# Cross-attention kernel: queries and keys as two 12-bit parts in float32r in place of three bf16 parts, banks assigned by the order, searches in pairs

**Trace summary.** The page is one execution under the profiler, slowest core; times in us unless marked ns, Lnnn a source line. Parts: engine busy times, 40 slices in busy tenths (PEclk is TensorE's granted clock), DMA queues, the critical chain, the costliest instruction groups (busy, mean ns, idle before and its releaser), DMA issues. The chain is left out here.

```text
span 2689.5 us, 44675 instructions
## 1 busy us (share of the span) xinstructions
PE 2528.8 (94%) x16892; PEld 827.7 (31%) x16892; DVE 2016.4 (75%) x3628; ACT 1684.8 (63%) x1869; POOL 377.4 (14%) x577
## 2 busy tenths in 40 slices
PE   5999999999999999999999999998999999999995
PEld 2232222222222222332432332332222222333334
DVE  5878889999999888668568558567876799575711
ACT  2255577767777677667557557664756466666671
POOL 3001020010010101012012012022112112020201
PEclk8789999999999999999999999999999899999998
DMA  4234232221122232122122122122222222121100
GB/s 151 59 97 137 66 101 66 55 58 54 55 65 49 54 82 56 32 59 65 25 63 60 25 66 72 35 89 75 83 82 65 69 84 61 34 63 35 34 10 16
DMA packets 201996, 168.62 MB, mean 63 GB/s; under 512 B 57222, under 2 KB 190598, under 8 KB 201782
## 3 DMA queue, kind: packets, MB, share of 16 engines
q1 hardware_dynamic: 200304, 164.09, 22.2%
q10 hardware_dynamic: 1478, 1.67, 0.2%
HBM read 120.57 MB, written 35.26 MB: 58 GB/s over the span
## 5 line engine op out<-in xcount | busy, mean ns | idle before, releaser
L1101 DVE TENSOR_REDUCE mx<-ps 128x1 f32<-128x512 f32 (+1 forms) x2880 | 1788.3, 677 | 289.0 <-PE ps L846 274.8
L1023 ACT ACTIVATE E<-ps 128x1024 f32<-128x1024 f32 (+1 forms) x1440 | 1420.1, 1022 | 557.7 <-PE ps L830 538.9
L830 PE MATMUL ps<-Q,K 64*128 64x512 bf16 (+2 forms) x5760 | 1079.8, 382 | 38.1 <-ACT E L1023 18.4
L846 PE MATMUL ps<-K,Q 64*128 64x512 bf16 (+1 forms) x3072 | 973.1, 375 | 39.7 <-DVE mx L1101 27.2
L896 PE MATMUL ps<-E,V 128*17 128x512 f32 (+1 forms) x5760 | 764.1, 602 | 27.4 <-ACT E L1023 21.5
L830 PEld LDWEIGHTS ps<-Q,K 64*128 64x128 bf16 (+2 forms) x5760 | 299.8, 95 | 821.9 <-ACT E L1023 390.0
L846 PEld LDWEIGHTS ps<-K,Q 64*128 64x128 bf16 x3072 | 257.3, 94 | 467.1 <-DVE mx L1101 330.3
L896 PEld LDWEIGHTS ps<-E,V 128*17 128x17 f32 (+1 forms) x5760 | 96.0, 95 | 272.0 <-issue 192.6
L1277 POOL CAST mp<-nm 128x16 bf16<-128x16 f32 x64 | 16.5, 257 | 987.8 <-DVE nm L1108 925.0
L964 PE MATMUL ps<-hT,ff 128*128 128x256 f32 x512 | 147.6, 424 | 1.5 <-ACT hT L1054 1.5
L974 PE MATMUL ps<-ff,hid 128*128 128x256 f32 x512 | 139.8, 401 | 3.3 <-ACT hid L1080 3.3
(11 more groups left out here) (86 smaller groups left out, 1066.4 us busy)
## 6 DMA issues: line engine op xcount, KB each, us to landing
K<-k_parts SPq DMA_DIRECT2D x1056, 64.0 KB, 2.0
Q<-q_parts SPq DMA_DIRECT2D x384, 64.0 KB, 2.0
q_parts<-parts SPq DMA_DIRECT2D x124, 128.0 KB
k_parts<-parts SPq DMA_DIRECT2D x108, 128.0 KB
aT<-O SPq DMA_DIRECT2D x256, 32.0 KB
inverse<-inverses SPq DMA_DIRECT2D x128, 64.0 KB
xs<-in_x SPq DMA_DIRECT2D x4, 512.0 KB, 10.3
Q<-mrow ACTq DMA_DIRECT2D x128, 6.0 KB
```

Of the source, the lines that this page charges most:

```text
L830: return eng.matmul(ps[0:u.KW[s], sbank(n) + half, :], K[p0:p0 + rows_, slot, part, p, at:at + u.KW[s]], Q[p0:p0 + rows_, v % N_QUERIES, p ...
L846: last = eng.matmul(ps[:, bank, i * u.KBW[kb]:(i + 1) * u.KBW[kb]], Q[p0:p0 + P // 2, v % N_QUERIES, 0, hd // 2, qt * P:(qt + 1) * P], K[p ...
L1023: eng.activation(E[0:u.KW[s], gs % N_EXP, 2 * p:2 * p + 2, :], ps[0:u.KW[s], sbank(n):sbank(n) + 2, :], ACT.Exp, scale=SCALE).then_inc(s_s ...
L1101: eng.tensor_reduce(to, of, AX.X, ALU.max).then_inc(s_rfree, 1)
```

**Timings so far.**

- time, median of 3 runs: 2686.68 us (2675.51 to 2686.93)
- profiled execution: its time, its span: 2691.36 us, 2689.5 us
- TensorE (PE) busy: 2528.8 us, 94%
- TensorE weight loads (PEld) busy: 827.7 us, 31%
- VectorE (DVE) busy: 2016.4 us, 75%
- ScalarE (ACT) busy: 1684.8 us, 63%
- GpSimd (POOL) busy: 377.4 us, 14%
- mean granted TensorE clock: 0.968
- score matmuls (L830): 5760, 1079.8 us busy
- search matmuls (L846): 3072, 973.1 us busy
- search reductions (L1101, VectorE): 2880, 1788.3 us busy
- exponentials (L1023, ScalarE): 1440, 1420.1 us busy
- value matmuls (L896): 5760, 764.1 us busy

**Computes.**

```python
# for each of 4 attentions: q, k, v = projections of a normalised x (or of the context)
scores = einsum('bhqd,bhkd->bhqk', qh, kh) / sqrt(16)
w = softmax(scores, axis=-1)
ctx = einsum('bhqk,bhkd->bhqd', w, vh)
# attention 0: 2048 queries x 2048 keys; attention 1: 2048 x 1601 keys of the context
# attentions 2 and 3: two halves of 1024 queries, each x 1024 keys
# then an output projection; after attentions 1 and 3 an MLP 256 -> 1024 -> 256
```

**Modification.** Each of query and key is kept as an upper part (the value with its low 12 bits masked off) and a lower part (the rest), both float32 that TensorE reads as float32r. A score is one matmul of 50 rows (upper x upper, upper x lower, lower x upper, and two rows for the maximum) where it was two, of 64 and 35 rows; a search has 48 rows where it had 64. The maximum is split into two parts on VectorE, where GpSimd and VectorE made three; the split of the projections loses its third part and its step on GpSimd. A load is two DMAs where it was six. The order model has new lengths, banks are given by the order to the one that comes free first, lone searches are put in pairs where it can be, and a second search stands behind the last score matmul of its piece.

```diff
-Q_STORED, Q_FIRST = (0, 1, 2, 0), (0, 0, 2)
-K_STORED, K_FIRST = (0, 1, 0, 2), (0, 1, 2)
-KM = 3
-MC = 5
+UPPER, LOWER = 0, 1
+Q_ROWS = UPPER, UPPER, LOWER
+K_ROWS = UPPER, LOWER, UPPER
+KQ = len(Q_ROWS) * DK
+KM = 2
+MASK = -4096
...
-ON_PE = {"S": 0.43, "F": 0.215, "W": 0.87, "FLIP": 0.3, "TR": 0.65, "QK": 0.87, "V": 0.87, "OP": 0.87, "FC1": 0.87, "FC2": 0.87, "MV": 2.4,
+ON_PE = {"S": 0.215, "F": 0.215, "W": 0.89, "FLIP": 0.25, "TR": 0.45, "QK": 0.86, "V": 0.86, "OP": 0.86, "FC1": 0.86, "FC2": 0.86, "MV": 2.4,
...
-ON_DVE = {"F": 0.63, "V": 0.42, "OP": 0.42, "FC2": 0.42, "MV": 0.4, "MG": 1.4, "MAX": 0.25, "INVERT": 0.25, "LN": 2.3, "SPLIT": 2.9}
-ON_POOL = {"LN": 6.3, "MAX": 1.6, "SPLIT": 2.4, "DIVIDE": 1.3, "PRE": 2.4}
-SWITCH = 0.09
+ON_DVE = {"F": 0.63, "V": 0.42, "OP": 0.42, "FC2": 0.42, "MV": 0.4, "MG": 1.4, "MAX": 0.5, "INVERT": 0.25, "LN": 2.3, "SPLIT": 2.2}
+ON_POOL = {"LN": 6.3, "DIVIDE": 1.3, "PRE": 2.4}
...
 S_LATE = 0.1
-FIT = (0.1, 0.8)
+GO_ON = 1.2
+STARVE = 0.3
+FIT = (0.1, 0.6)
...
+            v, k = self.find
+            finds.append((v, k + n) if k + n < UNITS[v].NA else (v + 1, k + n - UNITS[v].NA))
+            t = max(t, f) if n == 0 else max(t, f - ON_PE["F"])
+            end = t + ON_PE["S"] + ON_PE["F"]
         self.put("S", u.n, s, self.pair, tuple(finds))
+        slot = self.s_slot["S", u.n, s, self.pair] = self.s_free.index(min(self.s_free))
         self.pe = end
         for n in range(len(finds)):
-            self.found(t + 0.215 + 0.43 * n, True)
+            self.found(t + 0.215 + 0.215 * n, True)
...
             w_ok = w is not None and w <= now + SWITCH and (len(self.waiting) > 1 or s is None)
             d_ok = d and d[0] <= now
+            f2 = self.next_find(1)
+            pair_ok = f_ok and f2 is not None and f2 <= now + PAIR
+            backlog = self.dve - self.pe
+            more = d_ok and self.dense_last and backlog > GO_ON
             if d_ok and d[3] < 0:
                 self.dense(*d[:3])
+            elif more:
+                self.dense(*d[:3])
+                self.dense_last = False
             elif s_ok and (self.long_last or not (w_ok or d_ok)):
                 self.scores(s)
                 self.long_last = False
-            elif f_ok and (self.long_last or not (w_ok or d_ok)):
+            elif (pair_ok or f_ok and backlog < STARVE) and (self.long_last or not (w_ok or d_ok)):
                 self.finds(f)
                 self.long_last = False
             elif w_ok and (len(self.waiting) > 1 or not d_ok):
...
-                self.long_last = True
+                self.long_last = self.dense_last = True
+            elif f_ok and not s_ok:
+                self.finds(f)
+                self.long_last = False
...
         COL, ROW = w["col_at"], w["row_at"]
 
         xs = sb("xs", [P, S // P, D])
-        K = sb("K", [P, N_QUARTERS, 2, 2, BLK], BF16)
-        Q = sb("Q", [P, N_QUERIES, 2, 2, BLK], BF16)
+        K = sb("K", [P, N_QUARTERS, 2, BLK], F32R)
+        Q = sb("Q", [P, N_QUERIES, 2, BLK], F32R)
...
-            def score(v, s, p, half, part, n):
-                u, p0 = UNITS[v], P // 2 * half
-                slot, at, rows_ = QUARTER[v, s // 4] % N_QUARTERS, s % 4 * P, 2 * DK + KM if part else P // 2
-                return eng.matmul(ps[0:u.KW[s], sbank(n) + half, :], K[p0:p0 + rows_, slot, part, p, at:at + u.KW[s]],
-                                  Q[p0:p0 + rows_, v % N_QUERIES, part, p, :], start=(part == 0), stop=(part == 1))
+            def score(v, s, p, half):
+                u, bank, p0 = UNITS[v], sbank(("S", v, s, p)) + half, P // 2 * half
+                slot, at = QUARTER[v, s // 4] % N_QUARTERS, s % 4 * P
+                return eng.matmul(ps[0:u.KW[s], bank, :], K[p0:p0 + KQ + KM, slot, p, at:at + u.KW[s]],
+                                  Q[p0:p0 + KQ + KM, v % N_QUERIES, p, :], start=True, stop=True)
...
+                width = even(u.KBW[kb])
                 for i, qt in enumerate(tiles):
-                    last = eng.matmul(ps[:, bank, i * u.KBW[kb]:(i + 1) * u.KBW[kb]],
-                                      Q[p0:p0 + P // 2, v % N_QUERIES, 0, hd // 2, qt * P:(qt + 1) * P],
-                                      K[p0:p0 + P // 2, qn % N_QUARTERS, 0, hd // 2, 0:u.KBW[kb]], start=True, stop=True)
+                    last = eng.matmul(ps[:, bank, i * width:(i + 1) * width],
+                                      Q[p0:p0 + KQ, v % N_QUERIES, hd // 2, qt * P:(qt + 1) * P],
+                                      K[p0:p0 + KQ, qn % N_QUARTERS, hd // 2, 0:width], start=True, stop=True)
                 last.then_inc(s_rfull, 1)
 
             for piece in plan:
                 kind = piece[0]
                 if kind == "S":
                     _, v, s, p, finds = piece
-                    u, n = UNITS[v], s_no[piece[:4]]
                     if s == 0 and p == 0:
                         if v == 0:
-                            eng.wait_ge(s_const, CONST)
                             eng.wait_ge(s_key_ones, 32)
                         eng.wait_ge(s_laid, 32 * (v + 1))
-                    take_score_banks(n)
+                    take_score_banks(piece[:4])
 
                     x = 1 - search_half(*finds[0]) if finds else 0
-                    if not finds:
-                        score(v, s, p, 0, 0, n)
-                        score(v, s, p, 1, 0, n)
-                        score(v, s, p, 0, 1, n)
-                        last = score(v, s, p, 1, 1, n)
-                    else:
-                        score(v, s, p, x, 0, n)
+                    score(v, s, p, x)
+                    if finds:
                         search(*finds[0])
-                        score(v, s, p, x, 1, n)
-                        score(v, s, p, 1 - x, 0, n)
-                        if len(finds) == 2:
-                            search(*finds[1])
-                        last = score(v, s, p, 1 - x, 1, n)
+                    last = score(v, s, p, 1 - x)
                     last.then_inc(s_sfull, 1)
+                    if len(finds) == 2:
+                        search(*finds[1])
...
+                    v = piece[1]
+                    eng.wait_ge(s_m, v + 1)
+                    take_score_banks(piece)
                     for t in range(TB):
-                        last = eng.matmul(ps[:, sbank(n), t * P:(t + 1) * P], mp[:, t, :], identb[:, :], start=True, stop=True)
+                        last = eng.matmul(ps[0:HG * KM, sbank(piece), t * P:(t + 1) * P], mp[:, t, :], ident[:, :], start=True, stop=True)
...
-                        eng.wait_ge(s_m, MC * v)
+                        eng.wait_ge(s_m, v)
+                        eng.wait_ge(s_sfull, s_no["FLIP", v - 1] + 1)
                     eng.tensor_reduce(nm[:, :], mx[:, v % 2, :, 0:u.NKB], AX.X, ALU.max, negate=True).then_inc(s_nm, 1)
+                    eng.wait_ge(s_nm, 2 * v + 1)
+                    eng.tensor_scalar(nu[:, :].bitcast(I32), nm[:, :].bitcast(I32), MASK, None, ALU.bitwise_and).then_inc(s_nm, 1)
+                    eng.wait_ge(s_nm, 2 * v + 2)
+                    of, up = (ap.rearrange("p (a r t) -> p a r t", r=2, a=2) for ap in (nm[:, :], nu[:, :]))
+                    to = max_rows.rearrange("p t r m a -> p m a r t")
+                    eng.tensor_copy(to[:, 0], up)
+                    eng.tensor_tensor(to[:, 1], of, up, ALU.subtract).then_inc(s_m, 1)
                 elif kind == "INVERT":
...
                     for i in (job, job + 1):
-                        eng.tensor_copy(part_of(i, 0, nt), rest(i)[:, 0:nt]).then_inc(s_p1, 1)
+                        eng.tensor_scalar(upper(i, nt).bitcast(I32), lower(i, nt).bitcast(I32), MASK, None, ALU.bitwise_and).then_inc(s_upper, 1)
                     for i in (job, job + 1):
-                        eng.wait_ge(s_p1, i + 1)
-                        eng.tensor_tensor(rest(i)[:, 0:nt], rest(i)[:, 0:nt], part_of(i, 0, nt), ALU.subtract)\
-                            .then_inc(s_r1, 1)
-                    for i in (job, job + 1):
-                        eng.wait_ge(s_r1, i + 1)
-                        eng.tensor_copy(part_of(i, 1, nt), rest(i)[:, 0:nt]).then_inc(s_p2, 1)
+                        eng.wait_ge(s_upper, i + 1)
+                        eng.tensor_tensor(lower(i, nt), lower(i, nt), upper(i, nt), ALU.subtract).then_inc(s_lower, 1)
                 elif kind == "V":
                     _, a, tt = piece
...
-                elif kind == "MAX":
-                    v = piece[1]
-                    for n in range(MC):
-                        if n == 0:
-                            eng.wait_ge(s_nm, v + 1)
-                            if v >= 1:
-                                eng.wait_ge(s_sfull, s_no["FLIP", v - 1] + 1)
-                        else:
-                            eng.wait_ge(s_m, MC * v + n)
-                        m = n // 2
-                        to = max_rows[:, :, :, m, :].rearrange("p t r a -> p a r t")
-                        if n % 2 == 0:
```

(117 more changed lines are left out.)

100 lines of the change are left out of this document (46 added, 54 removed).

**Forecast.** The prediction took TensorE to bound most of the kernel, with VectorE close behind. It summed 2687 - 183 - 45 - 15 = 2444 us, with bank waits returning a little, and forecast 2450 us, between 2360 and 2570.

**After the run.** New time over old: 1.0624, so slower.

The kernel became slower: 2849.68 us (median of 4 runs, 2838.42 to 2864.39) where it took 2685.15 us before (median of 4 runs), a ratio of 1.0624 (95% interval 1.0565 to 1.0682). The forecast was 2450 us, between 2360 and 2570.

A forecast was written before the change was run, and what follows sets the result against it.

The forecast's parts named there:

- the saved pass: Score pieces, whole kernel: two matmuls instead of four save 183, 45 and 15 us.
- each piece saves one slot, if float32r streams as bf16 does: All 1,440 score pieces: one with two searches falls from three slots of 0.22 us to two.
- The rival: Score and search matmuls: 5,950 unhidden loads of 189 ns need 1125 us, giving about 2840 us; slower had chance 0.09.
- the 45 forecast before 1000 us: 200 to 1000 us: 120 us could go, but VectorE's 725 us at 96% busy take 755, so 45 go.
- 183 and 15: 1000 to 2600 us: 830 pieces save 0.22 us each, 183 us; the start and the end give 15.
- the stretch up to 1000 us had little room: 200 to 1000 us: TensorE busy 780 and VectorE 725 of 800 us, almost no room for a shorter TensorE.
- maxima and splits would about cancel on VectorE: VectorE: moving the maxima there costs about what the dropped splitting operation gives.
- the strongest way to the other side: Weight load of 128 columns: 189 ns in f32 against 94 in bf16, about 2840 us if unhidden; slower had chance 0.09.

The follow-up runs named there:

- the narrow kernel: The changed kernel with float32r kept, only 16 of 128 stationary columns per score and search matmul, and the order of the kernel before: 2640.69 us.

**Why the prediction was wrong.**

The kernel was forecast at 2450 us (2360 to 2570), from 2687, by one of three matmul slots of 0.22 us saved in each score piece; it took 2849.68.

**The main cause of the measured outcome is the load of the stationary side in float32r.** For 128 columns it takes 183 ns where bf16 takes 93 (medians at full clock). With the old order of pieces and one pass of 50 rows, the kernel took 2581.27 us with bf16 parts and 2801.47 us with float32r parts; with float32r but only 16 stationary columns, which leaves most scores out and whose load is 89 ns, it took 2640.69 us. So 161 of float32r's 220 us go with the load. In the changed kernel itself, with its new order, 16 columns brought 2849.68 down to 2729.74 us, 120 us; the rest of the loss, still 40 us over the kernel before, is not the load's. Against the kernel before (2690.39 us beside these) the whole is a sum of three: the saved pass gave 109 us, float32r cost 220, and the new order of pieces 48, together 159 us longer.

**The step that failed: "each piece saves one slot, if float32r streams as bf16 does".** The slots came close: pairs of matmuls within a burst (the score and search matmuls between two groups of value matmuls) start 0.237 us apart for 0.220. What the forecast left out of the sum is the head of each burst. Loads hide behind running matmuls, but the first one after a wait does not: the second pair starts 338 ns after the first for 226 in bf16. A plain step, two score pieces with four searches and a value group, has two such heads, the burst after the values and the lone fourth search, whose load starts only when VectorE has freed its bank. Both lie on the ring search, reduction, search, values, search. The step grew from 2.49 to 2.70 us, by nearly all of two times 0.11. It was bound by VectorE's reductions (four of 0.62 us), so a saved pass could give nothing there, while a later search was paid almost in full.

The plain steps alone do not carry the 161 us. Step by step, the kernel with 128 columns and the one with 16 differ by 155 us in their profiled executions: 42 in plain steps at full clock, 73 in other steps at full clock, and 40 in steps in which a kernel ran at half clock for a time. So about a quarter of what goes with the load came with a lower granted clock (317 us at half clock for 253). That the load brings this about is not shown.

**The rival was named but misread.** The forecast priced unhidden loads at 2840 us with a small chance, as 189 ns for every one of 5,950 matmuls on TensorE's sum. That the time came near that number is luck, for it came by another way: the loads inside a burst are nearly all hidden, those at its head delay VectorE and the exponentials, and the order adds a cost that the rival did not have.

**The saved pass was over-sized, 109 us for 243.** This is what one pass of 50 rows with two bf16 parts gave in the old order, with its smaller splits and transfers in it. In the profiled executions it gave 43 us up to the end of attention 0 (886 us before), close to the 45 forecast before 1000 us; behind it 69 us, where 183 and 15 were forecast. That forecast judged a whole stretch by its average: from 1000 to 2600 us VectorE was busy 1138 of 1600 us, so all 183 us were to go. But the stretch is a mix. 126 of its 419 steps were plain ones, bound by VectorE just as the earlier ones, and these gave nothing (2.487 us before, 2.484 with one bf16 pass). Steps that hold a piece of the projections or the MLP between their two score pieces gave both slots: 3.56 to 3.12 us with four searches (85 of them in the whole kernel), 3.12 to 2.69 without any (63). Those 148 account for 61 us; most of the rest lies in steps with fewer searches and in mixed ones.

**The order was left out of the sum, and costs 48 us with float32r** (2801.47 to 2849.68) and 79 with bf16 parts. Its steps with four searches let the values wait for an exponential of the same burst: 2.83 us for 2.70 in float32r, 2.71 for 2.48 in bf16. At the end of a unit the next unit's scores wait for their maximum: TensorE waits 16.2 us in all for the row of the maximum, with the old order 3.3 us, both with float32r. One such end in the changed kernel, in windows (span, busy time of TensorE, loads, VectorE, ScalarE, GpSimd, granted clock, transfers), and the wait at its end:

```profile
730.00:738.00 8.00, 7.62 (x48) 2.79 (x47) 6.92 (x12) 5.31 (x7) 0.00 (x0) 1.00 0.21 51
738.00:746.00 8.00, 5.29 (x33) 2.02 (x33) 5.78 (x13) 3.67 (x5) 0.00 (x0) 0.94 0.44 99
746.00:758.00 12.00, 11.64 (x43) 4.73 (x43) 6.71 (x12) 5.92 (x6) 0.00 (x0) 0.50 0.07 13
758.00:770.00 12.00, 11.66 (x73) 3.97 (x73) 10.13 (x17) 8.78 (x9) 0.00 (x0) 0.97 0.17 45
```

```profile
746.04 0.79 PE L854 MATMUL ps<-Q,K 50*128 50x512 f32 x1 [0.92 <-DMA Q<-mrow]
```

TensorE is busy 5.3 of the 8 us in which the maximum is flipped and laid beside the queries, and then runs 12 us at half clock, with 12 VectorE instructions in them for 17 in the 12 us after. From the first exponential to the last one of attention 0 the new order takes 895 us and the old one 808, both with float32r, and is at half clock for 152 us of them, the old one for 38. Behind attention 0 the new order is the faster one, 1835 us for 1882: its cost is a large loss and a smaller gain. Which of the order's rules does either (the search behind the last score, the pairs, the new lengths) was not tried alone.

**What stays open.** The 59 and 70 us that float32r costs beside the load were not parted. Three things are in them: the pairs 0.01 to 0.02 us further apart, larger transfers (180 MB on the main queue for 108), and a lower granted clock (0.952 in the narrow kernel with the old order, 0.966 with bf16, by 2 x (1 - clock) x span 254 us at half clock for 175). Of the transfers one effect is to be seen: at the start TensorE waits once for the first queries, 14.8 us in the narrow kernel and 2.6 us with bf16 parts. Nor was the load parted from the smaller part of a bank that a matmul of 16 columns writes.

**What was right:** that the stretch up to 1000 us had little room, since VectorE nearly fills it (with the old order and bf16 parts it is busy 566 of 600 us between 200 and 800); in the changed kernel it did not fill it, 616 of 800 us. Also that maxima and splits would about cancel on VectorE (2034.8 us busy for 2016.4), and that the load was the strongest way to the other side.

**What to carry to other kernels.**

Before a wider type halves the matmuls, price the load of its stationary side at the head of each burst, not only the stream: where TensorE runs in short bursts between waits, as here, every head lies open, and it is paid on the ring of the engine that waits for it. Read a saving from the kinds of steps, not from the busy share of a stretch: the same two slots gave 0.43 us in a step bound by TensorE and nothing in one bound by VectorE. And cross the parts of a change that does two things: here the single pass, with bf16 parts and so with less exact scores, was a gain of 4% (ratio 0.9605), hidden under two losses.

**What the runs showed of the hardware.**

- Load of the stationary side at full clock, medians: bf16, 128 columns, 93 ns; float32r, 128 columns 183, 64 columns 130, 16 columns 89. At half clock 102 for bf16 and 285 for float32r with 128 columns (with the old order). The Trainium skill, "TensorE: Matmul & The Clock Gate", section "Weight-path perf modes — Fast Weight Load (FWL) and DoubleRow", says that a fast load of about twice the speed is used for 128 columns of a type that is not FP32. The 93 and 183 ns here agree with it if float32r counts as FP32 there, which the section does not say.
- The Trainium skill, "TensorE: Matmul & The Clock Gate", section "LDWEIGHTS (loading the stationary operand)", gives the time as the number of columns divided by 1.2 in ns, independent of the rows. By that estimate it would be 107, 53 and 13 ns for 128, 64 and 16 columns. The float32r loads measured here, 183, 130 and 89, are longer by 76 to 77 ns each, so the slope agrees and a constant is missing; the measurement decides. That the rows do not matter was not tried.
- The distance of the first two pairs of a burst follows the load nearly one to one: 338, 285 and 241 ns in float32r for loads of 183, 130 and 89, and 226 in bf16 for 93.
- Two float32r matmuls of 50 and 48 rows on different halves of the partitions run side by side as the bf16 ones do (both start at 702.75 us in the changed kernel), and a pair of 512 columns follows the one before after 0.23 to 0.24 us, near the 0.22 of bf16.
- A stretch at half clock followed where TensorE had been busy 5.3 of 8 us (granted clock 0.50 for the next 12 us). The changed kernel has 43 stretches at half clock, the kernel before 19.
